# Layer-0 experts with 96 slots each, packed into column tiles of 32, the products of a unit issued tile by tile

### What does this kernel compute?

```python
E, F, TOPK = (8, 1024, 2)
probs = jax.nn.softmax(t @ gate_w, axis=-1)
topw, topi = jax.lax.top_k(probs, TOPK)
topw = topw / jnp.sum(topw, axis=-1, keepdims=True)
combine = jnp.zeros((T, E), t.dtype).at[jnp.arange(T)[:, None], topi].add(topw)
up = jnp.einsum('th,ehf->etf', t, w1)
gated = jax.nn.relu(up) * jnp.einsum('th,ehf->etf', t, w3)
down = jnp.einsum('etf,efh->eth', gated, w2)
out = jnp.einsum('eth,te->th', down, combine)
```

### Which lines change?

An expert now owns 96 slots, so the 8 experts have 768 slots, six blocks of 128. Four experts with 384 slots fill three blocks. A unit is one block and one chunk of the hidden width; 24 units replace the 32 steps. A block is four column tiles of 32 slots, and each tile belongs to one expert. The tokens are now the stationary operand, 32 columns on a quarter of the array, and the weights the moving one, 512 columns up and 256 down. The hidden values come out untransposed, so each unit gets two transposes and a copy on ScalarE, and the down product moves from one to two units behind. All products of a tile stand together, then those of the next tile. The weights are laid out anew, the scan's pieces are spread over fewer units, and the passes behind the branch become two more turns of the same code. The gather is 384 columns wide instead of 512; lists are turned and outputs scattered by blocks, six instead of eight.

```diff
-CAP = P
+CAP = 96
+SLOTS = X0 * CAP
+BLOCKS = SLOTS // P
...
+    NU = SLOTS // CAP * NQ0 * CAP // P
     RAW = 10
-    GE = BANK // CAP
+    GE = 4
+    NB = GE * CAP // P
+    NTILE = P // Q1
...
+    def unit(cls, v):
+        g, rest = divmod(v, NQ0 * cls.NB)
+        return (g,) + divmod(rest, cls.NB)
+    def chunk(cls, v, tile):
+        g, q, r = cls.unit(v)
+        return (g * NQ0 + q) * cls.GE + (r * cls.NTILE + tile) // (CAP // Q1)
...
-        for i in range(2):
+    def pe_up(self, pe, turn, v):
+        u, (g, q, r) = turn * self.NU + v, self.unit(v)
+        chunks = [turn * self.NS + self.chunk(v, tile) for tile in range(self.NTILE)]
+        for s in range(chunks[0], chunks[-1] + 1):
+            self.loaded(pe, s)
...
+        wait_after(pe, self.g_made, u - 1)
+        for tile, s in enumerate(chunks):
+            for c in range(KH):
+                rows, first = slice(tile * Q1, (tile + 1) * Q1), (g * self.NB + r) * P + tile * Q1
+                mm = self.nc.tensor.matmul(self.ps_uv[u % 2][rows, :], self.buf["x"][:, c, first:first + Q1], self.raw(s)[:, c * 2 * FS0:(c + 1) * 2 * FS0],
+                                           start=c == 0, stop=c == KH - 1, tile_position=(0, tile * Q1))
+        mm.then_inc(self.uv_made, 1)
+
+    def pe_turn(self, pe, turn, v):
+        u = turn * self.NU + v
+        pe.wait_ge(self.g_made, u + 1)
+        wait_after(pe, self.gt_copied, u)
+        for j in range(JS0):
+            mm = self.nc.tensor.transpose(self.ps_gt[:, j * P:(j + 1) * P], self.buf["g"][:, u % 2, j * P:(j + 1) * P],
+                                          self.k["ident"])
+        mm.then_inc(self.g_turned, 1)
+
+    def pe_down(self, pe, turn, v):
+        u, (g, q, r) = turn * self.NU + v, self.unit(v)
+        pe.wait_ge(self.gt_copied, u + 1)
...
+        for tile in range(self.NTILE):
             for j in range(JS0):
...
+                rows, raw = slice(tile * Q1, (tile + 1) * Q1), self.raw(turn * self.NS + self.chunk(v, tile))
+                mm = self.nc.tensor.matmul(self.ps_ye[r][rows, :], self.buf["g_t"][:, u % 2, j * P + tile * Q1:j * P + (tile + 1) * Q1],
+                                           raw[:, UV0 + j * H:UV0 + (j + 1) * H], start=q == 0 and j == 0 and r != 1, stop=q == NQ0 - 1 and j == JS0 - 1 and r != 0,
+                                           tile_position=(0, tile * Q1))
         mm.then_inc(self.d_made, 1)
...
+    def act_take_gt(self, act, turn, v):
+        u = turn * self.NU + v
+        act.wait_ge(self.g_turned, u + 1)
+        wait_after(act, self.d_made, u - 1)
+        self.nc.scalar.activation(self.buf["g_t"][:, u % 2], self.ps_gt, ACT.Copy).then_inc(self.gt_copied, 1)
...
+    def pe_step(self, pe, turn, s):
+        if s < self.NU:
+            self.pe_up(pe, turn, s)
+        if 1 <= s <= self.NU:
+            self.pe_turn(pe, turn, s - 1)
+        for b in self.finished(s, 4):
+            self.pe_scatter(pe, turn, b)
+        if 2 <= s < self.NU + 2:
+            self.pe_down(pe, turn, s - 2)
...
-    PLACES = 10
+    AT = (0, 0, 1, 1, 2, 3, 3, 4, 5, 6)
+    SECOND = 6
```

### Where does the old version spend its time?

The page is one execution under the profiler, slowest core; times in us unless marked ns, Lnnn a source line. Parts: engine busy times, 40 slices in busy tenths (PEclk is TensorE's granted clock), DMA queues, the critical chain, the costliest instruction groups (busy, mean ns, idle before and its releaser), DMA issues. The chain is left out here.

```text
span 321.8 us, 5190 instructions; the slowest of 8 cores (319.0 to 321.8 us)
## 1 busy us (share of the span) xinstructions
PE 289.0 (90%) x1938; PEld 234.3 (73%) x1938; DVE 140.5 (44%) x374; ACT 129.4 (40%) x346; POOL 3.4 (1%) x14
## 2 busy tenths in 40 slices
PE   7898999999979854999999999999944997999993
PEld 7755766776658744999998998999844774656683
DVE  1334555465536792112621353225123288880231
ACT  1547556655648822332232211112020677522230
POOL 0000000000000000000000000000002000000000
PEclk9999999999999995899999999999996999999999
DMA  7999998000000042257789787437863815000000
GB/s 155 278 292 301 336 331 277 8 0 3 0 2 1 1 171 67 98 198 224 262 244 298 225 267 257 157 142 252 300 211 119 290 20 114 0 2 2 0 0 16
DMA packets 13650, 47.63 MB, mean 148 GB/s; under 512 B 1320, under 2 KB 6712, under 8 KB 12344
## 3 DMA queue, kind: packets, MB, share of 16 engines
q1 hardware_dynamic: 13192, 45.99, 44.8%
q10 hardware_dynamic: 432, 1.28, 1.7%
HBM read 47.10 MB, written 0.17 MB: 147 GB/s over the span
## 5 line engine op out<-in xcount | busy, mean ns | idle before, releaser
L999 PE MATMUL banks<-t_kv,t_raw 128*128 128x128 f32 x512 | 65.2, 282 | 7.6 <-PEq L2069 7.6
L999 PEld LDWEIGHTS banks<-t_kv,t_raw 128*128 128x128 f32 x512 | 63.0, 198 | 10.5 <-issue 9.6
L1056 DVE TENSOR_TENSOR t_x_g<-t_x_r,banks 128x256 f32<-128x256 f32 x32 | 13.5, 421 | 69.1 <-ACT t_x_r L1044 69.0
L1044 ACT ACTIVATE t_x_r<-banks 128x256 f32<-128x256 f32 x32 | 12.3, 383 | 73.2 <-PE banks L999 73.2
L1011 PE MATMUL banks<-t_raw,t_x_g 128*128 128x256 f32 x128 | 33.0, 381 | 0.1
L85 PE MATMUL banks<-t_ones 128*128 128x128 f32 x136 | 20.1, 312 | 10.1 <-PEq L2069 7.6
L85 PEld LDWEIGHTS banks<-t_ones 128*128 128x128 f32 x136 | 19.1, 225 | 10.8 <-issue 7.7
L559 ACT ACTIVATE t_probs<-banks,t_nb 128x256 f32<-128x256 f32 (+1 forms) x64 | 25.9, 424 | 0.0
L1011 PEld LDWEIGHTS banks<-t_raw,t_x_g 128*128 128x128 f32 x128 | 21.9, 191 | 2.1 <-DVE t_x_g L1056 0.5
L493 PE MATMUL banks<-t_hn_t,t_weights 128*128 128x256 f32 x64 | 16.6, 381 | 1.2 <-DVE t_pt_b L596 1.2
L501 PE MATMUL banks<-t_weights,t_o 128*128 128x256 f32 x64 | 16.6, 381 | 0.0
(11 more groups left out here) (304 smaller groups left out, 474.7 us busy)
## 6 DMA issues: line engine op xcount, KB each, us to landing
t_raw<-in_x_w SPq DMA_DIRECT2D x32, 768.0 KB, 5.7
t_raw<-in_x_w SPq DMA_DIRECT2D x7, 1088.0 KB, 6.8
t_weights<-in_wq_tiles SPq DMA_DIRECT2D x4, 512.0 KB, 13.7
t_weights<-in_wo_tiles SPq DMA_DIRECT2D x4, 512.0 KB, 13.5
t_in_raw<-in_in_w SPq DMA_DIRECT2D x1, 1344.0 KB, 7.1
t_in_raw<-in_in_w SPq DMA_DIRECT2D x1, 1160.0 KB, 15.0
t_x_raw<-in_x_w SPq DMA_DIRECT2D x1, 1088.0 KB, 10.3
t_s_delta<-in_delta SPq DMA_DIRECT2D x1, 1024.0 KB, 7.0
```

What stands on the lines that cost most here:

```text
L999: mm = self.nc.tensor.matmul(self.ps_uv[s % 2][:, (i * JS0 + j) * CAP:(i * JS0 + j + 1) * CAP], raw[:, first:first + P], self.buf["x"][:, ...
L1044: self.nc.scalar.activation(self.buf["r"][:, s % 2], self.ps_uv[s % 2][:, 0:JS0 * CAP], ACT.Relu).then_inc(self.relued, 1)
L1056: self.nc.vector.tensor_tensor(self.buf["g"][:, s % 2], self.buf["r"][:, s % 2], self.ps_uv[s % 2][:, JS0 * CAP:], ALU.mult).then_inc(self ...
```

### What were the times without the change?

| what | value |
|---|---|
| time, median of 3 runs | 324.11 us (324.01 to 324.5) |
| the profiled execution, time | 323.95 us |
| its span, slowest core | 321.8 us |
| PE (TensorE matmul) busy | 289.0 us, 90% of the span |
| DVE (VectorE), ACT (ScalarE) busy | 140.5 us, 129.4 us |
| up products, L999, 512 matmuls | 65.2 us busy |
| down products, L1011, 128 matmuls | 33.0 us busy |

### Faster or slower?

Change in run time: -2.3%.

The changed kernel takes 316.81 us against 324.31 us, both medians: a ratio of 0.9765, 95% interval 0.9748 to 0.9782, 7.5 us faster. One run of it at 356.94 us, in which one half of the chip had a lower TensorE clock, is left out of the ratio. The profiled run took 316.22 us; its slowest core has a span of 314.1 us. 24 units, fewer and dearer than the 32 steps, are the gain: the 384 up products on the page are 24 units of 16, so the turns behind the branch did not run.

A forecast was written before the change was run, and what follows sets the result against it. The prediction took TensorE to bound the expert stage. It put the units at 80 us more than the steps, with about 5 us given back by gathers, scatters and list turns, and forecast 396 us, range 313 to 408.

The forecast's parts named there:

- the other side: Expert units: the engine looks far enough ahead to keep all four tiles busy, ending near 315 us; faster 0.30.
- What bounds the stage: Expert stage: TensorE sets the pace, busy in every microsecond from 130 to 200 us, while DMA engines have room.
- The price of a unit with all tiles at work: Expert units: some 2.9 us each, 3.2 with changes of tiling; 24 units make 77 us against 85 us for 32 steps.
- terms for passes and transposes: Per unit: 4 x 0.43 us up, 4 x 0.215 us down and 0.25 us for transposes.
- changes of tiling: Per unit: switching the array's tiling raises some 2.9 us to 3.2 us.
- the engine stops at the third matmul of a tile: Expert units: one matmul running, one loaded per tile, then a stop; ten passes instead of four, about 6.9 us a unit.
- the pessimistic model: Expert units: four matmuls in a row delay the next tile by two passes; 165 us in all, 80 us more.
- The small savings: Outside the units: shorter gathers, six scatters instead of eight and fewer list turns give back about 5 us.

The follow-up runs named there:

- in rounds: The changed kernel with the up and down loops exchanged, so a unit's products go round the four tiles instead of tile by tile; 315.61 us, 0.9721 of before.

### Why was the prediction wrong?

The forecast was 396 us, slower with a chance of 0.67. The measured 316.81 us is the other side that the prediction had named, some 315 us, with a chance of 0.30 for faster; its range, 313 to 408 us, held both.

- **What bounds the stage was right.** TensorE is busy for 100.18 of the 102.27 us of the expert stage after and for 109.32 of 110.52 before, and what a unit costs it decides the time.
- **The price of a unit with all tiles at work was right.** It was put at 3.2 us for each of 24 units, 77 us against 85 us; measured are 3.12 us and 74.9 us against 84.8. Its terms for passes and transposes come to 2.83 us, and the rest of the 3.2, for changes of tiling, had no row behind it; measured, 0.15 us more goes to the up, 0.11 to the transposes and 0.03 to the down.
- **The step that failed: that the engine stops at the third matmul of a tile.** The prediction took 128 small matmuls of layer 1, 32 in a row on each column tile, which took 3.94 us as if one after another, and carried that over to four in a row: ten passes for an up instead of four, 4.3 us, and 6.9 us a unit. An up takes 1.87 us. With two in a row on each tile instead of four, the up takes 1.83 us and the kernel 315.61 us. And the layer-1 product that had misled, put in runs of four, takes 1.41 us instead of 3.87, and the kernel 313.81 us. So with four in a row on a tile TensorE starts the other tiles' matmuls long before that run is done, and with 32 in a row it does not; two points, at two and at 32 in a row, did not say where between them the overlap ends, and the prediction chose the pessimistic model that fitted both.
- **Its own sum was not 396 us.** 324 us, 80 more for the units and about 5 less for gathers, scatters and lists make 399 us.
- **The small savings did not come.** The sum counted about 5 us for gathers, scatters and lists, the way to 315 us about 1. The start of the stage moved by only 0.3 us and the rest of the stage outside units and tail saved 1.0. Against that the last three blocks of output, scattered one after another behind the last product, cost 2.6 us more than the last expert before, and 0.9 us was lost behind the stage. That the other side, 315 us, came within 2 us is in part luck: the units saved 9.9 us instead of 8, and the small terms cost 2.2 us instead of saving 1.

The Trainium skill, in "TensorE: Matmul & The Clock Gate", Part 3, The mechanism, says that TensorE's queue is a reorder window 64 deep that pulls loads of weights ahead of matmuls in flight, where they go to other rows of the array or to the background weight buffer. The trace agrees as to loads: eight have been issued by 200.19 us at the head of an up, while its first four matmuls, begun at 200.03, still run and the second round starts only at 200.46. The same section says that matmuls start and end strictly in program order. That does not fit here: the first matmul of the fourth tile is the thirteenth in the program; if each waited its turn, nine passes of 0.43 us, 3.9 us by this estimate, would go by before it could start, and the whole up takes 1.87 us. The program's order does reach the engine, as a group of four loads takes 0.15 to 0.17 us tile by tile and 0.13 us in rounds.

**The main cause of the gain** is that there are 24 units instead of 32 steps, 74.9 us of TensorE instead of 84.8, and it needs both halves of the change. 96 slots alone, without tiles, gave 323.2 us: with weights as the stationary side an up took 1.75 us with 96 moving columns and 1.79 with 128. Tiles alone, with 128 slots, gave 343.14 us: a unit of 128 slots costs 3.12 us on tiles against 2.65 us for a step, and 0.36 of the 0.47 us more is its two transposes. Packing lets the saved slots add up to whole units: 0.75 x 3.12 = 2.34 us for what cost 2.65, a gain of 12%, and with one expert to a unit a loss of 18%.

### What carries over to other kernels?

When rows of a list stand empty, ask which operand they are: as moving columns beside a 128-wide load of weights, a quarter fewer saved 2% of the up; they save more only once whole units fall away. Column tiles of different owners make that possible, and pay if the price of their dearer unit relative to the old one, times the share of units left, is under one (here 3.12 / 2.65 x 0.75 = 0.88). In products on column tiles keep runs on one tile short, two to four matmuls; whether tile by tile or in rounds then hardly matters (0.7 us over 24 units), but 32 in a row lose the overlap. Look also at what all ends at once: three blocks finishing together put 2.6 us more behind the last product.

### What did the runs show of the hardware that was not expected?

Four tiles overlap across a run of four matmuls each, so that up to eleven matmuls stand in the program between two that run at the same time; an up takes 1.87 us for 16 passes of 0.43 us. A run of 32 matmuls of 32 columns on one tile does not overlap with the other tiles: 30 ns a matmul against 11 ns in runs of four. An up with 96 moving columns is paced by something other than its columns: 16 matmuls take 1.75 us, 0.109 us each, and matmuls of 64 columns on the full array also took 0.11 us (16 of the scan in 1.73 us in the kernel before). The granted clock fell to 0.50 in the tail of the changed kernel's stage, on four of the eight cores, behind idle times of 1.40 and 0.69 us, and four scatter matmuls took 1.02 us there instead of 0.58 in the kernel before.
